# A decoder's cross attention: the router's VectorE work placed ahead of each tile's addition, and beta's product placed in the last tile's step

## The chip, the cores and the metric

The kernel runs on one core of one Trainium2 chip. The core has five engines with a queue each: TensorE (PE, whose weight loads are listed as PEld), VectorE (DVE), ScalarE (ACT), GpSimd (POOL) and SyncE (SP), which here only issues DMAs. Engines wait for one another by semaphores. The metric is the device time of one launch in microseconds (us), as the median of several runs.

## The reference

Six sublayers follow one another on x of 32 x 64 tokens with 256 features, each added to x. Those that matter here:

```python
x = x + _L0_attn_ref(_layernorm(x), ...)
x = x + _L0_xattn_ref(_layernorm(x), ctx_512, Wq, Wkv_expand, Wout)
x = x + _L0_ffn_ref(_layernorm(x), wg, w1, v1, w2)
x = x + _L1_attn_ref(_layernorm(x), W_in, b_in, W_out, b_out, gamma, beta)
...
def _L0_ffn_ref: logits = x @ wg.T; weights, idx = top_k(softmax(logits), 8); weights /= sum(weights)
                 out = sum over the 8 experts of weight * ((silu(x @ w1) * (x @ v1)) @ w2)
def _L1_attn_ref: Xn = _layernorm(X, gamma, beta);  QKV = Xn @ W_in + b_in
```

`beta @ W_in` doesn't depend on x, so the kernel adds it to `b_in` once ("beta's product"). All of it is in fp32 arithmetic or close to it.

## The kernel before, in words

The 2048 tokens lie in SBUF as 16 tiles `X[:, t]` of 128 partitions x 256 fp32 (NT = 16). Four tiles (TG = 4) make a group, and there are four groups (NG). The stages run one behind the other, each in a block in which every engine has its own instruction list, written out by hand; a block ends when all engines have ended.

**Cross attention** (`layer0_cross`, from L1478) is a software pipeline with one step for each tile t. In a step, TensorE does in this order: `turn(t)` (eight transposes of the probabilities, L1663), `score(t + 1)` (L1639, L1653), `turn_z(t + 2)` (transposes of the normed tile, L1612), `mix_values(t)` (L1672), `make_k` and `make_vq(t + 2)` (L1621 to L1632), `turn_out(t)` (L1682), `project(t)` (L1691), and then `extra(t)`. VectorE does: `split_low(t - 1)` (the low halves of two experts' weights, L1879; 1536 columns for an even n of weights, 768 for an odd one), `norm_x(t + 2)` (L1843), `shift(t + 1)` (L1855, L1858), `norm(t)` (L1864, L1868), `build_keys(t + 2)` (L1849) and last `add(t)` (L1874), the addition of the projected tile to X, which waits for `project(t)`. `turn_out(t)` on TensorE waits for `norm(t)`, `turn_z(t + 2)` for `norm_x(t + 2)`, and `score(t + 1)` for `shift(t)`.

Beside this, the stage prepares the first group of the **experts** (the mixture of 32): the **router's** work. In steps 5 to 12 `extra(t)` transposes the router's weights (t = 5) and the four normed tiles `mz` (t = 6 to 9), computes the logits into `turn_ps` (t = 10, L394), and transposes the weights (t = 12, L438). Its VectorE work stands in the step's loop (L1889 to L1913): `find_stats` (four `BN_STATS`, four `BN_AGGR`) in step 4 ahead of `norm`; `norm_tile` (`mz`) in steps 6 to 9 ahead of `norm_x`; `choose` (copies the logits out of PSUM, the eight largest, the mask) in step 11 ahead of `split_low`; `weigh` in step 12 ahead of `split_low`; `low_z` in step 13 ahead of `norm_x`. After the logits, TensorE's `turn_z(13)` waits for `less`, which `choose` raises once the logits are copied out and the largest is subtracted.

SyncE's queue loads the experts' weights in pieces n = 0 to 15, each behind `lows` of piece n - 2; ahead of n = 12 it also loads the weights of the next-but-one stage (`mixer_w.load`: W_in, W_out, b_in, b_out, gamma, beta).

**The experts** (`layer0_experts`, from L1918) go through the four groups, `it` = 0 to 3, with 24 chunks of 128 hidden columns each. For a chunk TensorE does `up` (L2035, twelve matmuls of 512 columns) and `down` of the chunk before the last (L2044). In the last group, ahead of chunk 4, TensorE computes beta's product (`turn_beta`, L2058: two matmuls of 512 and two of 256 columns in fp32, into `aux_ps`); VectorE spreads beta over `moe_beta` at n = 1 (L2160) and adds the product to `b_in` at n = 8 (L2165).

## Time and profile before

| What | Value |
|---|---|
| Median of 3 runs | 1367.62 us (1367.23 to 1371.89) |
| The profiled execution's own time | 1368.65 us |
| Its span, first to last instruction | 1366.8 us |
| PE busy / DVE / ACT / POOL, of the span | 86% / 64% / 45% / 36% |
| Mean granted TensorE clock | 0.928 of full speed |
| Cross attention, first normed tile to the experts' first matmul | 450.4 to 620.5 us |
| Experts | 620.5 to about 1012 us |

Times inside the profile are us from the span's start. In a timeline a row is: start, duration, engine, line, operation, output <- inputs, shapes, and in brackets how long the engine was idle ahead of it and what ended that.
### The profile page before, as it was taken

The numbers are of one execution on the slowest core, as the hardware profiler recorded it, in microseconds if no ns is written. First come the engines' busy times: TensorE is split into PE (matmuls) and PEld (weight loads), VectorE is DVE, ScalarE is ACT, GpSimd is POOL, SyncE is SP. The second block draws the span as 40 slices with busy tenths as digits, with TensorE's granted clock in tenths as the row PEclk, the third lists the DMA queues.
The fourth block names the chain that finished last, engine by engine and source line by source line (L and its number), as shares of the span: only waits on it lengthen the run. The fifth ranks groups of instructions, "written<-read, shape, count | busy, mean of one in ns | idle before, by whom it ended". The sixth has DMA issues, their size and how long they took to land. (4 is left out here: it accounts for less than half of the span.)

```text
span 1366.8 us, 24663 instructions
## 1 busy us (share of the span) xinstructions
PE 1178.5 (86%) x9328; PEld 752.8 (55%) x9336; DVE 868.6 (64%) x1668; ACT 611.2 (45%) x1122; POOL 491.3 (36%) x479
## 2 busy tenths in 40 slices
PE   4688877899997798889999999999977868788776
PEld 2455554565664576764656665656544535555444
DVE  2788873435431467655668667666666867766884
ACT  2577764435422356552332333332334545655553
POOL 4666660022122100002233333333326763342784
PEclk9799996999999689988999999999989989978997
DMA  4113000000000122415122122121200000000000
GB/s 142 35 32 72 1 2 1 1 1 1 1 1 0 36 59 71 117 50 170 57 78 68 57 72 62 63 72 63 71 14 1 1 1 2 2 2 1 4 29 31
DMA packets 53210, 52.75 MB, mean 39 GB/s; under 512 B 26778, under 2 KB 38884, under 8 KB 53092
## 3 DMA queue, kind: packets, MB, share of 16 engines
q1 hardware_dynamic: 52344, 50.90, 12.4%
q8 instruction: 75, 1.23, 0.4%
q10 hardware_dynamic: 748, 0.26, 0.1%
q14 instruction: 43, 0.35, 0.1%
HBM read 48.79 MB, written 2.36 MB: 37 GB/s over the span
## 5 line engine op out<-in xcount | busy, mean ns | idle before, releaser
L2004 POOL TENSOR_TENSOR moe_h_low<-moe_hid,moe_h_high 128x512 f16<-128x512 f32 x96 | 111.9, 1165 | 260.1 <-ACT moe_h_high L2109 259.7
L2109 ACT ACTIVATE moe_h_high<-moe_hid 128x512 f16<-128x512 f32 x96 | 60.4, 630 | 242.2 <-DVE moe_hid L2149 242.2
L2145 DVE SCALAR_TENSOR_TENSOR moe_tmp<-moe_slot_ps,moe_sg 128x512 f32<-128x512 f32 x96 | 66.0, 687 | 93.7 <-PE moe_slot_ps L2035 52.8
L2035 PE MATMUL moe_slot_ps<-moe_z_high,w_high 128*128 128x512 f16 x384 | 115.4, 382 | 2.7 <-DVEq L2132 2.2
L2035 PE MATMUL moe_slot_ps<-moe_z_low,w_high 128*128 128x512 f16 x384 | 115.2, 382 | 0.0
L2035 PE MATMUL moe_slot_ps<-moe_z_high,w_low 128*128 128x512 f16 x384 | 115.1, 382 | 0.0
L2044 PE MATMUL moe_out_ps<-w_high,moe_h_high 128*128 128x256 f16 x384 | 104.7, 273 | 1.0 <-POOL moe_h_low L2004 1.0
L2044 PE MATMUL moe_out_ps<-w_low,moe_h_high 128*128 128x256 f16 x384 | 104.7, 273 | 0.0
L2044 PE MATMUL moe_out_ps<-w_high,moe_h_low 128*128 128x256 f16 x384 | 104.7, 273 | 0.0
L557 POOL TENSOR_TENSOR rr<-rr,cst 128x32 f32<-128x32 f32 x16 | 87.2, 5450 | 2.6 <-issue 0.5
L2149 DVE TENSOR_TENSOR moe_hid<-moe_tmp,moe_spread 128x512 f32<-128x512 f32 x96 | 67.2, 700 | 16.5 <-issue 10.2
L2674 PEld LDWEIGHTS g_out_ps<-g_vk,g_probT 128*64 128x64 f32 x1024 | 36.0, 150 | 55.3 <-ACT g_probT L2738 50.5
L2104 ACT ACTIVATE moe_sg<-moe_slot_ps 128x512 f32<-128x512 f32 x96 | 56.2, 585 | 19.0 <-PE moe_slot_ps L2035 18.8
L2733 ACT ACTIVATE g_prob<-g_prob 128x1024 f32<-128x1024 f32 x32 | 33.8, 1057 | 65.7 <-DVE g_prob L2794 65.7
L2035 PEld LDWEIGHTS moe_slot_ps<-moe_z_high,w_low 128*128 128x128 f16 x384 | 37.8, 99 | 46.1 <-issue 1.4
L2035 PEld LDWEIGHTS moe_slot_ps<-moe_z_low,w_high 128*128 128x128 f16 x384 | 37.8, 98 | 46.0 <-issue 1.1
L2791 DVE TENSOR_REDUCE g_best<-g_score_ps 128x16 f32<-128x1024 f32 x32 | 39.1, 1221 | 34.6 <-PE g_score_ps L2656 34.5
L2674 PE MATMUL g_out_ps<-g_vk,g_probT 128*64 128x18 f32 x1024 | 39.3, 221 | 22.4 <-ACT g_probT L2738 22.2
L1338 ACT ACTIVATE f_sil<-f_chunk_ps 128x512 f32<-128x512 f32 (+1 forms) x56 | 33.1, 593 | 56.1 <-PE f_chunk_ps L1302 35.0
L2035 PEld LDWEIGHTS moe_slot_ps<-moe_z_high,w_high 128*128 128x128 f16 x384 | 37.5, 99 | 30.7 <-issue 4.0
L2044 PEld LDWEIGHTS moe_out_ps<-w_high,moe_h_high 128*128 128x128 f16 x384 | 37.6, 98 | 16.4 <-POOL moe_h_low L2004 2.7
L1429 DVE SCALAR_TENSOR_TENSOR f_unit<-f_chunk_ps,f_sil 128x512 f32<-128x512 f32 (+1 forms) x24 | 16.5, 689 | 46.0 <-ACT f_sil L1338 46.0
(404 smaller groups left out, 3054.5 us busy)
## 6 DMA issues: line engine op xcount, KB each, us to landing
moe_spread<-moe_routes SPq DMA_DIRECT2D x64, 192.0 KB, 2.7
moe_spread<-moe_routes SPq DMA_DIRECT2D x64, 128.0 KB, 2.9
moe_spread<-moe_routes SPq DMA_DIRECT2D x64, 64.0 KB, 2.6
x_up_raw<-in_L_ffn_w_dram SPq DMA_DIRECT2D x16, 192.0 KB, 2.7
x_up_raw<-in_L_ffn_v_dram SPq DMA_DIRECT2D x16, 192.0 KB, 3.3
x_down_raw<-in_L_ffn_w_dram SPq DMA_DIRECT2D x8, 384.0 KB, 3.3
X<-in_x_dram SPq DMA_DIRECT2D x4, 512.0 KB, 9.2
feed_raw<-in_L_attn_mem_w_dram SPq DMA_DIRECT2D x4, 512.0 KB, 6.5
```

Of the source, the lines that this page charges most:

```text
L557: return pool.tensor_tensor(out, out, half, ALU.pow)
L1338: act.activation(sil[0:rows, n % 2, :], chunk_ps[0:rows, b, :], ACT.Silu, scale=1 / W_SCALE).then_inc(curved, 1)
L2004: pool.tensor_tensor(h_low[:, b, :], hid[:, b, :], h_high[:, b, :], ALU.subtract).then_inc(lows, 1)
L2035: i = nc.tensor.matmul(slot_ps[:, b, x, :], ws[:, c, x, chunk_at(n)], zs[:, it % 2, c, :], start=k == 0, stop=k == 3 * C - 1)
L2044: i = nc.tensor.matmul(out_ps[:, j, :], hs[:, b, j * P:(j + 1) * P], ws[:, bass.ds(n, 1), :].rearrange("p a d -> p (a d)"), start=first an ...
L2104: act.activation(sg[:, sb, :], slot_ps[:, sb, 0, :], ACT.Silu, scale=1 / W_SCALE).then_inc(silu, 1)
L2109: act.activation(h_high[:, n % 2, :], hid[:, n % 2, :], ACT.Copy).then_inc(highs, 1)
L2145: dve.scalar_tensor_tensor(tmp[:, b, :], slot_ps[:, b, 1, :], H_SCALE / W_SCALE, sg[:, b, :], ALU.mult, ALU.mult).then_inc(taken, 1)
L2149: dve.tensor_tensor(hid[:, b, :], tmp[:, b, :], spread[:, m % RING, :], ALU.mult).then_inc(fed, 1)
L2674: i = nc.tensor.matmul(out_ps[half, hp * 2 * W:(hp + 1) * 2 * W], probT[:, u % 2, hp, half], vk[:, it * PT + u // 2, pair, b, :, :].rearra ...
L2733: act.activation(prob[:, u % 2, :], prob[:, u % 2, :], ACT.Exp, scale=GD ** -0.5).then_inc(exped, 1)
L2791: dve.tensor_reduce(best[:, u % 2, :], score, AX.X, ALU.max)
```

## The change

In the cross attention, a new function `beside(t)` holds all of the router's VectorE work and is called between `build_keys(t + 2)` and `add(t)`. `find_stats` is taken apart: one `BN_STATS` in each of steps 1 to 4, and `gather_stats` (four `BN_AGGR`) in step 4. `choose` is split into `take_logits` (the copy out of PSUM, in step 11 behind `split_low` and ahead of `norm_x`) and `pick` (the rest, in `beside(11)`). TensorE's `turn_z(13)` waits for `lg_in`, raised by the copy, in place of `less`. Beta's product leaves the experts: in `beside(14)` VectorE spreads beta over the buffer of `mz`; in step 15 TensorE computes the 256-column part ahead of `mix_values(15)` and the 512-column part behind it, both into `score_ps`; `beside(15)` adds them to `b_in` ahead of `add(15)`. `mixer_w.load` stands ahead of n = 10 in place of n = 12.

```diff
+    def take_logits(self, dve, g, ps):
+        dve.wait_ge(self.logits, count(g, 1, 0))
+        return dve.tensor_copy(self.lg[:, :, :], ps[:, 0:TG * E].rearrange("p (j e) -> p j e", e=E))
+
+    def pick(self, dve):
         lg, best, ex, rest = self.lg, self.best, self.ex, self.rest
-        dve.wait_ge(self.logits, count(g, 1, 0))
-        dve.tensor_copy(lg[:, :, :], ps[:, 0:TG * E].rearrange("p (j e) -> p j e", e=E))
-        dve.drain()
         for j in range(TG):
             dve.max(best[:, j, :], lg[:, j, :])
...
-                    if n == 12:
+                    if n == 10:
                         mixer_w.load(nc, sp)
...
                     if t == LOGITS:
-                        pe.wait_ge(route.less, 1)
+                        pe.wait_ge(lg_in, 1)
...
+                def bias_of_beta(a, n):
+                    for c in range(C):
+                        i = nc.tensor.matmul(score_ps[:, a // 512, 0:n], beta[:, c, :], mixer_w.win[:, c, a:a + n], start=c == 0, stop=c == C - 1)
+                    return i
...
+                    if t == NT - 1:
+                        pe.wait_ge(mzready, TG + 1)
+                        bias_of_beta(512, 256)
                     mix_values(t)
+                    if t == NT - 1:
+                        bias_of_beta(0, 512).then_inc(biased, 1)
...
+                def beside(t):
+
+                    if 1 <= t <= TG:
+                        dve.bn_stats(route.st[:, t - 1, :], Xt[:, t - 1, :])
+                    if t == TG:
+                        dve.drain()
+                        route.gather_stats(dve)
+                    if MZ <= t < MZ + TG:
+                        j = t - MZ
+                        if j == 0:
+                            dve.wait_ge(route.rstds, 1)
+                        if j >= 2:
+                            dve.wait_ge(extras, j)
+                        route.norm_tile(dve, mz[:, t % 2, :], Xt, 0, j).then_inc(mzready, 1)
+                    if t == LOGITS + 1:
+                        route.pick(dve)
+                    if t == LOGITS + 2:
+                        route.weigh(dve, 0)
+                    if t == LOGITS + 3:
+                        route.low_z(dve, 0)
+                    if t == NT - 2:
+                        dve.wait_ge(mixer_w.here, 16 * 6)
+                        for c in range(C):
+                            i = dve.tensor_copy(beta[:, c, :], mixer_w.gb[:, 1, c:c + 1].broadcast_to([P, P]))
+                        i.then_inc(mzready, 1)
+                    if t == NT - 1:
+                        dve.wait_ge(biased, 1)
+                        for a, n in ((0, 512), (512, 256)):
+                            b = mixer_w.b_in[:, a:a + n]
+                            dve.tensor_tensor(b, b, score_ps[:, a // 512, 0:n], ALU.add)
...
                 for t in range(NT):
-                    if t == LOGITS + 1:
-                        route.choose(dve, 0, turn_ps)
-                    if t == LOGITS + 2:
-                        route.weigh(dve, 0)
                     if t:
                         split_low(t - 1)
-                    if MZ <= t < MZ + TG:
...
-                        route.norm_tile(dve, mz[:, t % 2, :], Xt, 0, j).then_inc(mzready, 1)
-                    if t == LOGITS + 3:
-                        route.low_z(dve, 0)
+                    if t == LOGITS + 1:
+                        route.take_logits(dve, 0, turn_ps).then_inc(lg_in, 1)
                     if t + 2 < NT:
                         norm_x(t + 2)
                     if t + 1 < NT:
                         shift(t + 1)
-                    if t == TG:
-                        route.find_stats(dve, Xt, 0)
                     norm(t)
                     if t + 2 < NT:
                         build_keys(t + 2)
+                    beside(t)
                     add(t)
...
-                        if not more and n == 4:
-                            turn_beta()
```

What the experts lose besides `turn_beta` are VectorE's two copies at n = 1 and its two additions at n = 8 of the last group.

The order of instructions at the places that the prediction speaks of. First VectorE in step 11 of the cross attention, before, from the addition of step 10 on (`moe_lg` are the logits, `x_z` is the normed tile that `turn_z(13)` waits for):

```order
L1874 TENSOR_TENSOR X<-X,x_ko_ps 128x256
L400 COPY moe_lg<-x_turn_ps 128x128
L403 MAX moe_best<-moe_lg 128x8 x4
L405 TENSOR_TENSOR moe_ex<-moe_lg,moe_best 128x128
L408 MATCH_REPLACE moe_rest<-moe_best,moe_lg 128x32 x4
L410 TENSOR_TENSOR moe_rest<-moe_rest,moe_lg 128x128
L1879 SCALAR_TENSOR_TENSOR w_low<-x_up_raw,w_high 128x4x384
L1843 TENSOR_SCALAR x_z<-X,x_mv,x_rstd 128x256
L1855 TENSOR_REDUCE x_best<-x_score_ps 128x16
```

The same place after the change, on to the addition of step 11:

```order
L1896 TENSOR_TENSOR X<-X,x_ko_ps 128x256
L1901 SCALAR_TENSOR_TENSOR w_low<-x_up_raw,w_high 128x4x384
L407 COPY moe_lg<-x_turn_ps 128x128
L1865 TENSOR_SCALAR x_z<-X,x_mv,x_rstd 128x256
...
L1871 TENSOR_TENSOR x_kbd<-x_ko_ps,tab 128x512
L412 MAX moe_best<-moe_lg 128x8 x4
L414 TENSOR_TENSOR moe_ex<-moe_lg,moe_best 128x128
L417 MATCH_REPLACE moe_rest<-moe_best,moe_lg 128x32 x4
L419 TENSOR_TENSOR moe_rest<-moe_rest,moe_lg 128x128
L1896 TENSOR_TENSOR X<-X,x_ko_ps 128x256
```

Only the copy of the logits still stands ahead of `x_z`; the choosing stands behind the keys (`x_kbd`), ahead of the addition. Second, TensorE's last step, before, from `turn(15)` to the experts' first matmul:

```order
L1663 MATMUL x_probT_ps<-tab,x_prob 128x128 x8
L1672 MATMUL x_out_ps<-x_vk,x_probT 64x34 x16
L1682 MATMUL x_turn_ps<-tab,x_mix 128x128 x2
L1691 MATMUL x_ko_ps<-x_woutT,x_aoT 128x256 x2
L1554 UNCONDITIONAL_BRANCH
L2023 UNCONDITIONAL_BRANCH
L2035 MATMUL moe_slot_ps<-moe_z_high,w_high 128x512 x2
```

And after the change:

```order
L1675 MATMUL x_probT_ps<-tab,x_prob 128x128 x8
L1734 MATMUL x_score_ps<-m_win,x_mz 128x256 x2
L1684 MATMUL x_out_ps<-x_vk,x_probT 64x34 x16
L1734 MATMUL x_score_ps<-m_win,x_mz 128x512 x2
L1694 MATMUL x_turn_ps<-tab,x_mix 128x128 x2
L1703 MATMUL x_ko_ps<-x_woutT,x_aoT 128x256 x2
```

Beta's product (L1734) stands around `mix_values(15)`, ahead of `turn_out(15)` in TensorE's queue; in the experts its four matmuls are gone.

## Rows read from the trace of the kernel before

**Rows 1.** Windows: busy us of PE, PEld, DVE, ACT, POOL; granted clock, DMA, GB/s.

```profile
578.30:585.20 6.90, 6.43 (x24) 4.91 (x23) 2.48 (x8) 3.01 (x8) 0.00 (x0) 0.51 0.26 67
585.20:609.00 23.80, 19.42 (x274) 14.78 (x273) 16.90 (x24) 14.75 (x25) 0.00 (x0) 1.00 0.26 71
609.00:612.50 3.50, 3.20 (x12) 2.39 (x11) 1.97 (x2) 0.27 (x1) 0.00 (x0) 0.51 0.00 0
612.50:615.90 3.40, 1.56 (x34) 1.22 (x34) 0.80 (x3) 1.57 (x3) 0.00 (x0) 1.00 0.00 0
...
620.40:626.10 5.70, 5.61 (x14) 2.00 (x15) 0.21 (x1) 1.55 (x2) 0.14 (x3) 0.50 0.66 198
...
640.00:920.00 280.00, 279.42 (x1744) 170.68 (x1743) 196.15 (x438) 94.87 (x156) 89.94 (x93) 1.00 0.21 66
```

**Rows 2.** Timeline of TensorE, steps 3 to 5: the starts of `turn`.

```profile
502.22 1.04 PE L1663 MATMUL x_probT_ps<-tab,x_prob 128*128 128x128 f32 x8
...
510.23 1.04 PE L1663 MATMUL x_probT_ps<-tab,x_prob 128*128 128x128 f32 x8
...
519.98 1.04 PE L1663 MATMUL x_probT_ps<-tab,x_prob 128*128 128x128 f32 x8
```

**Rows 3.** Timeline of VectorE, step 4.

```profile
515.51 1.40 DVE L382 BATCH_NORM_STATS2 moe_st<-X 128x6 f32<-128x256 f32 x4
516.98 0.38 DVE L385 BATCH_NORM_AGGREGATE moe_mv<-moe_st 128x2 f32<-128x6 f32 x4
...
520.18 0.42 DVE L1874 TENSOR_TENSOR X<-X,x_ko_ps 128x256 f32<-128x256 f32 x1 [1.28 <-PE x_ko_ps L1691]
```

**Rows 4.** Timeline of VectorE, step 11.

```profile
571.78 0.29 DVE L400 COPY moe_lg<-x_turn_ps 128x128 f32<-128x128 f32 x1 [1.28 <-PE x_turn_ps L394]
...
573.71 0.29 DVE L410 TENSOR_TENSOR moe_rest<-moe_rest,moe_lg 128x128 f32<-128x128 f32 x1
574.08 1.76 DVE L1879 SCALAR_TENSOR_TENSOR w_low<-x_up_raw,w_high 128x1536 f16<-128x1536 f32 x1
575.75 0.41 DVE L1843 TENSOR_SCALAR x_z<-X,x_mv,x_rstd 128x256 f32<-128x256 f32 x1
```

**Rows 5.** Timeline of TensorE, steps 11 to 14: `turn`, `turn_z(13)`, `turn_out(14)`.

```profile
571.58 1.07 PE L1663 MATMUL x_probT_ps<-tab,x_prob 128*128 128x128 f32 x8
576.26 0.41 PE L1612 MATMUL x_turn_ps<-tab,x_z 128*128 128x128 f32 x2 [1.87 <-issue]
...
583.90 1.66 PE L1663 MATMUL x_probT_ps<-tab,x_prob 128*128 128x128 f32 x8
...
592.98 1.04 PE L1663 MATMUL x_probT_ps<-tab,x_prob 128*128 128x128 f32 x8
...
601.68 1.04 PE L1663 MATMUL x_probT_ps<-tab,x_prob 128*128 128x128 f32 x8
607.80 0.44 PE L1682 MATMUL x_turn_ps<-tab,x_mix 128*128 128x128 f32 x2 [2.30 <-DVEq L1870]
```

**Rows 6.** Timeline of VectorE, steps 12 and 13: first and last of `weigh`; `low_z`.

```profile
584.48 0.28 DVE L420 TENSOR_TENSOR moe_ex<-moe_rest,moe_ex 128x128 f32<-128x128 f32 x1
...
585.45 0.29 DVE L426 TENSOR_TENSOR moe_wt<-moe_ex,moe_sm 128x128 f32<-128x128 f32 x1
...
594.75 1.22 DVE L433 TENSOR_TENSOR moe_z_low<-moe_zT,moe_z_high 128x1024 f16<-128x1024 f32 x1
```

**Rows 7.** Timeline, experts' last group: beta's product and TensorE's next matmul.

```profile
927.63 2.75 PE L2058 MATMUL moe_aux_ps<-m_win,moe_beta 128*128 128x512 f32 x8
...
930.21 0.59 PE L2035 MATMUL moe_slot_ps<-moe_z_high,w_high 128*128 128x512 f16 x2
```

**Rows 8.** Timeline of TensorE, step 15: `mix_values`, `turn_out`, `project`.

```profile
613.31 1.13 PE L1672 MATMUL x_out_ps<-x_vk,x_probT 128*64 128x34 f32 x32 [1.11 <-ACT x_probT L1786]
615.34 0.44 PE L1682 MATMUL x_turn_ps<-tab,x_mix 128*128 128x128 f32 x2 [0.91 <-DVEq L1870]
...
616.25 2.08 PE L1691 MATMUL x_ko_ps<-x_woutT,x_aoT 128*128 128x256 f32 x4 [0.47 <-ACT x_aoT L1792]
```

**Rows 9.** Windows: the stage's start, columns as in rows 1.

```profile
455.50:486.20 30.70, 25.95 (x165) 18.79 (x166) 9.81 (x27) 10.95 (x23) 2.81 (x2) 0.50 0.00 1
```

More of the change, by code:

```diff
@@ L383, in find_stats, with gather_stats @@
         dve.drain()
+        self.gather_stats(dve)
+    def gather_stats(self, dve):
         for j in range(TG):
@@ L1541, in layer0_cross @@
         mz = sc.sb("x0_mz", [P, 2, D])
-        mzready, extras, extra_in = s("mz"), s("extras"), s("extra_in")
+        mzready, extras, extra_in, lg_in = s("mz"), s("extras"), s("extra_in"), s("lg_in")
+        beta = mz[:, :, 0:P]
+        biased = s("biased")
         WG, MZ, LOGITS, WEIGHTS = 5, 6, 10, 12
@@ L1972, in layer0_experts @@
         q_blk = sc.sb("moe_q_blk", [P, 2, QN // MXB])
-        beta = sc.sb("moe_beta", [P, C, P])
         late_stats, late_rstds = att.late_stats, att.late_rstds
-        folded, biased = s("folded"), s("biased")
         with nc.Block() as block:
@@ L2051, in turn_z @@
                     turn_tiles(nc, aux_ps[:, :, :], z, K["ident"]).then_inc(turned, 1)
-                def turn_beta():
-                    pe.wait_ge(folded, 1)
-                    pe.wait_ge(wt_in, NG)
-                    for a, n in ((0, 512), (512, 256)):
-                        for c in range(C):
-                            i = nc.tensor.matmul(aux_ps[:, a // 512, 0:n], beta[:, c, :], mixer_w.win[:, c, a:a + n], start=c == 0, stop=c == C - 1)
-                    i.then_inc(biased, 1)
                 def begin(it):
@@ L2155, in fold @@
                 def fold(n):
-                    wout, b_in, gb = mixer_w.wout, mixer_w.b_in, mixer_w.gb
-                    if n == 1:
-                        dve.wait_ge(mixer_w.here, 16 * 6)
-                        for c in range(C):
-                            i = dve.tensor_copy(beta[:, c, :], gb[:, 1, c:c + 1].broadcast_to([P, P]))
-                        i.then_inc(folded, 1)
-                    if n == 8:
-                        dve.wait_ge(biased, 1)
-                        for a, m in ((0, 512), (512, 256)):
-                            dve.tensor_tensor(b_in[:, a:a + m], b_in[:, a:a + m], aux_ps[:, a // 512, 0:m], ALU.add)
+                    wout, gb = mixer_w.wout, mixer_w.gb
                     if n == 10:
```

8 lines of the change are left out of this document (3 added, 5 removed).

## The prediction

> **What bounds the kernel now.** I read the windows of busy time and granted clock first, then the timeline of the cross attention engine by engine, and last the experts' last group.
>
> In the experts TensorE is busy 279.42 of 280 us at its upper level, 2.4 GHz [rows 1]: whatever leaves its queue there leaves the time. In the cross attention a step without router work takes 8.01 us from one `turn` to the next (502.22 to 510.23) [rows 2]. In it TensorE waits for little; VectorE idles 1.28 us ahead of `add(t)`, for `project(t)` [rows 3]. That gap is VectorE's only sizeable one in each step, and whatever stands anywhere else on VectorE can reach TensorE. It does so in three steps:
> - Step 4 lasts 9.75 us (510.23 to 519.98) [rows 2]; four `BN_STATS` and four `BN_AGGR`, 515.51 to 517.36 [rows 3], stand ahead of `norm(4)`, for which `turn_out(4)` waits.
> - Step 11 lasts 12.32 us (571.58 to 583.90), and `turn_z(13)` is late by 1.87 [rows 5], because VectorE chooses from 571.78 to 574.00, then splits 1536 columns in 1.76, and only then, at 575.75, makes the normed tile [rows 4]. Behind the stall TensorE's granted clock falls to its lower level, 1.2 GHz, from 578.3 to 585.2 [rows 1].
> - Step 13 lasts 8.70 us (592.98 to 601.68) [rows 5]; `low_z`, 1.22, stands ahead of the normed tile [rows 6].
>
> **The change part by part.** Against the profiled execution's 1368.65 us, which is 1.03 above the median of the runs (1367.62):
>
> 1. *Step 4's statistics.* Four pieces of 0.35 (1.40 / 4) go into the gaps of steps 1 to 4, in step 4 with 0.38 of aggregation and a drain: some 0.9 at most in a gap of 1.28 [rows 3]. Step 4 falls to 8.01: **-1.74**. GpSimd's power for the router starts some 1.5 us later, and is first needed two steps on.
> 2. *Steps 6 to 9, `mz`.* The same kind of instruction on the same shape as `x_z`, 0.41 [rows 4], in the gap of 1.28, and over before `project` ends, behind which TensorE transposes it. **0**; were the gap gone, 0.41 a step. Before, it cost little, since VectorE had slack ahead of the scores.
> 3. *Step 11's choosing.* Ahead of `x_z(13)` stay `split_low` (1.76) and the copy (0.29); without the 1.9 us of choosing the tile is ready before `score(12)` ends, so the stall of 1.87 goes. The low spell behind it should go too; then step 11 is 8.01 instead of 12.32: **-4.31**. `pick` takes some 1.9 (572.1 to 574.00) in a gap of 1.28, so `add(11)` is 0.6 late. Behind it are queued `split_low(11)` with 768 columns, half the work of step 11's, and `norm_x(14)`; both have that much slack, and `turn_z(14)` stays on time. ScalarE's exponential, which waits for `pick`'s subtraction, comes behind ScalarE's four copies of the values, later still.
> 4. *Step 12.* `turn(12)` ran at the lower level, 1.66 against 1.04: -0.62 [rows 5]. `weigh` takes 1.26 (584.48 to 585.74) [rows 6] and now fills the gap of 1.28 to its end, while TensorE's transposes of the weights follow `project(12)` directly; I take 0.3 of wait there (bounds 0, if it just fits, and 1.26, if it starts when TensorE is ready). Together **-0.3**.
> 5. *Step 13.* `low_z`, 1.22, fits in 1.28: 8.70 goes to 8.01, **-0.69**.
> 6. *The experts.* The four matmuls held TensorE from 927.63 to 930.21 [rows 7]: **-2.58**. Up to there it has no idle time, so all of it counts. VectorE loses two copies and two additions in that group, off the path.
> 7. *Step 15.* By columns the 2.58 is 0.86 for the 256 part and 1.72 for the 512 part. The 256 part runs in the 1.11 us for which `mix_values(15)` waited for ScalarE's copy [rows 8]: hidden at the upper level; at the lower 1.72, of which 0.61 isn't. The 512 part stands ahead of `turn_out(15)`, which waited 0.91 for VectorE [rows 8]: 0.81 late at the upper level, 2.53 at the lower (3.44 - 0.91). So the bounds are +0.8 and **+3.1**. On the other side, `project(15)` took 2.08 at the lower level [rows 8]; with TensorE kept busy ahead of it, it may run at the upper one, where it takes half: -1.0. I take **0**, as the stretch in which most of it falls, 612.5 to 615.9, was granted 1.00 [rows 1]. VectorE's two additions to `b_in`, 0.42 for 256 columns like the addition to X [rows 3], so at most 1.3 for 768, run while TensorE and ScalarE do `turn_out` and `project`, some 2.5 us.
> 8. *The experts' start.* From 620.4 to 626.1 TensorE ran at the lower level [rows 1], about 2.6 us lost (5.61 busy at half rate, beside 0.2 us for the rest). The product keeps TensorE busier just before, but the end of the block leaves it idle as today. Bounds 0 and -2.6; I take **0**, as the idle of 2.30 ahead of `turn_out(14)` [rows 5], the nearest one, was also followed by a lower level, 609.0 to 612.5 [rows 1].
> 9. *The loads.* SyncE issues the six DMAs of the next-but-one stage two pieces earlier, and pieces 10 and 11 come behind them in its queue. SyncE waits there for VectorE's `split_low` anyway, and a piece has about a step of 8 us ahead of its use: **0**. Spreading beta in `beside(14)` is two copies of 128 columns, under 0.41 each by `x_z` [rows 4], in front of an addition that waits for `project(14)`: 0.
>
> Sum: -1.74 - 4.31 - 0.3 - 0.69 - 2.58 = **-9.6 us**, that is 1359.0 for an execution like the profiled one, and 1358.0 for the median. 0.5% of the time, about what a measurement of this kernel tells from no change, is 6.8 us: the line to "faster" is 1360.8.
>
> **The rivals.**
>
> *A: the low spell in step 11 or 12 comes anyway.* The gaps of TensorE that remain in every step might be enough for the clock to fall. Then parts 3 and 4 give the stall alone: 2.4 + 0.6 less, so 1361.0. For it: after the fall in step 11 nothing else in the trace shows which part of the stretch decided. Against it: from 585.2 to 609.0, three steps with the same small gaps, TensorE was busy 19.42 of 23.80 us and was granted 1.00 throughout [rows 1], and 0.65 more of wait in step 13 didn't change that. The Trainium skill's page "TensorE: Matmul & The Clock Gate", section "A second HAM failure mode: psum-queue depth-cycling", says that frequent short idles between groups of matmuls are enough for the clock to go back and forth; by that rule this rival's time holds, and the trace of these three steps does not agree with it. Chance 0.13.
>
> *B: step 15 runs at the lower level.* The idle of 2.30 in step 14 stays [rows 5], and behind it the clock fell for 3.5 us [rows 1]. If it stays down through the beta product, part 7 costs 3.1: 1361.1. It decides by whether the level rises before the 512-column part, as it did at 612.5. Chance 0.17.
>
> *C: slower.* The place is the cross attention's end and the experts' start, the mechanism a lower level that doesn't end. Beta's products put fp32 work where the clock is already low, and the spell could then last like the one at this stage's start: 30.7 us at 0.50 with TensorE busy 25.95 [rows 9]. In the experts every us of it costs half a us. It is slower than before once the spell there is longer than the present 5.7 us by 19; at 19 + 14 more it passes the 0.5%; with a spell of 60 us, twice that row, it is 1358.0 + 27 + 3.1 = 1388. Against it: the experts' dense matmuls ended the spell within 5.7 us [rows 1]. Chance 0.02.
>
> *D: the gap isn't free.* If `add(t)` must not be late, the pieces in ten steps cost what they cost before, and only the experts' 2.58 and the stall of step 11 remain: 1367.6 - 2.6 - 1.9 = 1363.1. For it: `split_low`, `norm_x` and the next load all follow `add(t)` in VectorE's queue. Against it: a wait of 1.28 stood there in a plain step [rows 3], and all pieces but `pick` are shorter. Chance 0.06.
>
> **How the numbers follow.** My forecast, -9.6, has 0.62. Its own range runs from 1355.0 (part 8 at -2.6 and some of the -1.0 of part 7) to 1360.0 (part 7 at +0.8, part 4 with 1.26 of wait). A and B lie at 1361, D at 1363. The range from 1354.8 to 1362.2 takes in the forecast, A and B with half a us of spread on each side, and leaves out C, most of D and the tails of the forecast. Faster by over 0.5% (under 1360.8): 0.60 of the forecast, 0.11 of A and B, which lie at the line, together 0.71. Slower by over 0.5%: C, 0.02. The rest, 0.27, is within 0.5%.
>
> **What would show it.** In the changed profile, step 4 (from `turn` to `turn`) is near 8.0, step 11 near 8 and TensorE's clock 1.00 from step 1 to step 14; `turn_z(13)` has no wait. `add(11)` is the only addition that VectorE and not `project` holds up. In step 12 the transposes of the weights wait 0 to 0.4 for `weigh`. In the experts' last group chunk 4 follows without the 2.58. In step 15 the rows of the product show its price: 0.86 and 1.72 or twice that. The prediction is wrong if a lower level shows between steps 5 and 13, if the additions to X have lost their wait for `project` in plain steps, or if ScalarE waits for a piece of weights behind the earlier load.

## The result, and the profile after

The changed kernel's median is 1363.68 us (1359.92 to 1365.21, 9 runs), beside 1370.41 (1364.04 to 1375.69) for the kernel before in the same runs: a ratio of 0.9951, 95% interval 0.9934 to 0.9969. So it is faster, by 6.7 us of the 9.6 that were summed, which is just under 0.5%, and the time lies above the predicted range. The kernel before is itself 2.8 us above the 1367.62, the median of three runs, from which the forecast was counted. The profiled execution took 1364.09 us, its span is 1362.3, and the mean granted clock 0.922, which is lower than before (0.928).

In the cross attention and at the experts' start, the windows of the changed kernel (columns as in [rows 1]):

```profile
482.10:597.50 115.40, 106.49 (x1387) 82.71 (x1386) 86.75 (x143) 75.11 (x148) 1.21 (x2) 1.00 0.32 88
597.50:604.30 6.80, 6.04 (x18) 4.41 (x18) 2.63 (x5) 2.53 (x4) 0.00 (x0) 0.50 0.00 0
604.30:611.10 6.80, 4.45 (x43) 2.65 (x42) 2.99 (x6) 0.75 (x3) 0.13 (x2) 1.00 0.00 0
611.10:614.50 3.40, 3.12 (x8) 1.20 (x9) 0.00 (x0) 1.50 (x2) 0.21 (x4) 0.50 0.45 158
614.50:640.00 25.50, 25.50 (x150) 14.40 (x148) 16.06 (x35) 6.92 (x13) 8.11 (x8) 1.00 0.70 206
```

The spell that step 11 had in [rows 1] is gone: the granted clock is 1.00 from step 1 until 597.5, late in step 14. The timeline of TensorE in the changed kernel, for [rows 2, 5, 8]: the `turn`s of steps 3 to 5 and 11 to 15, `turn_z(13)` at 569.72, and from 597.78 on the end of the stage.

```profile
499.88 1.04 PE L1675 MATMUL x_probT_ps<-tab,x_prob 128*128 128x128 f32 x8
...
507.90 1.04 PE L1675 MATMUL x_probT_ps<-tab,x_prob 128*128 128x128 f32 x8
...
515.92 1.04 PE L1675 MATMUL x_probT_ps<-tab,x_prob 128*128 128x128 f32 x8
...
566.99 1.07 PE L1675 MATMUL x_probT_ps<-tab,x_prob 128*128 128x128 f32 x8
569.72 0.44 PE L1624 MATMUL x_turn_ps<-tab,x_z 128*128 128x128 f32 x2
...
575.04 1.04 PE L1675 MATMUL x_probT_ps<-tab,x_prob 128*128 128x128 f32 x8
...
583.64 1.04 PE L1675 MATMUL x_probT_ps<-tab,x_prob 128*128 128x128 f32 x8
...
591.65 1.04 PE L1675 MATMUL x_probT_ps<-tab,x_prob 128*128 128x128 f32 x8
...
597.78 0.69 PE L1694 MATMUL x_turn_ps<-tab,x_mix 128*128 128x128 f32 x2 [2.30 <-DVEq L1892]
598.95 2.08 PE L1703 MATMUL x_ko_ps<-x_woutT,x_aoT 128*128 128x256 f32 x4 [0.47 <-ACT x_aoT L1814]
600.81 1.92 PE L1675 MATMUL x_probT_ps<-tab,x_prob 128*128 128x128 f32 x8
602.52 1.91 PE L1734 MATMUL x_score_ps<-m_win,x_mz 128*128 128x256 f32 x4
604.36 1.13 PE L1684 MATMUL x_out_ps<-x_vk,x_probT 128*64 128x34 f32 x32
605.42 1.98 PE L1734 MATMUL x_score_ps<-m_win,x_mz 128*128 128x512 f32 x4
607.24 0.38 PE L1694 MATMUL x_turn_ps<-tab,x_mix 128*128 128x128 f32 x2
608.09 1.13 PE L1703 MATMUL x_ko_ps<-x_woutT,x_aoT 128*128 128x256 f32 x4 [0.47 <-ACT x_aoT L1814]
...
611.38 1.01 PE L2074 MATMUL moe_slot_ps<-moe_z_high,w_high 128*128 128x512 f16 x2 [2.16 <-DVEq L2161]
```

Steps 4, 11 and 13 have become 8.02, 8.05 and 8.01 us long; step 12 has 8.60 and step 14 9.16. `turn_z(13)` waits for nothing. The idle of 2.30 in front of `turn_out(14)` stands as it did, and the lower level now begins there: `project(14)`, `turn(15)` and the 256-column part of beta's product take about twice their time, the 512-column part and `project(15)` are at the upper level again.

VectorE's timeline in the changed kernel, in steps 4, 11, 12 and 13 (for [rows 3, 4, 6]):

```profile
514.74 0.42 DVE L1906 BATCH_NORM_STATS2 moe_st<-X 128x6 f32<-128x256 f32 x1
515.23 0.38 DVE L388 BATCH_NORM_AGGREGATE moe_mv<-moe_st 128x2 f32<-128x6 f32 x4
516.12 0.42 DVE L1896 TENSOR_TENSOR X<-X,x_ko_ps 128x256 f32<-128x256 f32 x1 [0.51 <-PE x_ko_ps L1703]
...
573.86 0.46 DVE L412 MAX8 moe_best<-moe_lg 128x8 f32<-128x32 f32 x4
...
575.41 0.29 DVE L419 TENSOR_TENSOR moe_rest<-moe_rest,moe_lg 128x128 f32<-128x128 f32 x1
575.78 0.42 DVE L1896 TENSOR_TENSOR X<-X,x_ko_ps 128x256 f32<-128x256 f32 x1
...
582.84 0.29 DVE L435 TENSOR_TENSOR moe_wt<-moe_ex,moe_sm 128x128 f32<-128x128 f32 x1
583.26 0.42 DVE L1896 TENSOR_TENSOR X<-X,x_ko_ps 128x256 f32<-128x256 f32 x1
...
590.48 1.22 DVE L442 TENSOR_TENSOR moe_z_low<-moe_zT,moe_z_high 128x1024 f16<-128x1024 f32 x1
591.86 0.42 DVE L1896 TENSOR_TENSOR X<-X,x_ko_ps 128x256 f32<-128x256 f32 x1 [0.16 <-PE x_ko_ps L1703]
```

The number in brackets shows how much of the gap is left: 0.51 in step 4, 0.16 in step 13, none in steps 11 and 12. `project(11)` ended at 575.20 (574.09 + 1.11), so `pick` holds `add(11)` up by 0.58.

So the edited stages did what they should. Set beside each other, stage by stage in the two profiled executions (us; a stage ends at the last TensorE instruction of its last kind):

| Stage | before | after | difference |
|---|---|---|---|
| to the first normed tile of the cross attention | 450.4 | 452.5 | +2.1 |
| from there to step 3 | 51.8 | 47.4 | -4.4 |
| step 3 to the experts' first matmul | 118.3 | 111.5 | -6.8 |
| experts | 391.4 | 387.3 | -4.1 |
| mixer | 83.9 | 82.9 | -1.0 |
| **grouped attention** | **167.0** | **175.2** | **+8.2** |
| quantised feed-forward | 99.8 | 101.3 | +1.5 |

The two edited rows gain 10.9. The largest other difference is in a stage that the change doesn't touch, the second layer's grouped attention. The same stage in the windows, first of the kernel before, then of the changed one:

```profile
1095.80:1262.80 167.00, 132.99 (x1633) 86.73 (x1630) 115.64 (x207) 88.21 (x116) 64.53 (x73) 0.87 0.01 1
```

```profile
1081.60:1256.80 175.20, 141.93 (x1633) 92.74 (x1631) 115.64 (x207) 88.62 (x116) 64.49 (x73) 0.81 0.01 1
```

TensorE has the same 1633 rows, VectorE is busy for the same 115.64 us, and TensorE for 8.9 more, at a mean granted clock of 0.81 in place of 0.87. It does the same work for longer at the lower level.

### The profile page after: what moved, and what is told of

Same layout as the page of the kernel before. It is cut to its first block and busy times, and to the rows that moved or that the text cites. A ratio compares the mean times of both kernels' runs of the same rounds, so it can differ in the third digit from the quotient of the medians.

```text
span 1362.3 us, 24669 instructions
## 1 busy us (share of the span) xinstructions
PE 1182.9 (87%) x9336; PEld 754.4 (55%) x9336; DVE 869.9 (64%) x1668; ACT 610.8 (45%) x1122; POOL 492.7 (36%) x479
## 5 line engine op out<-in xcount | busy, mean ns | idle before, releaser
L2684 PE MATMUL g_probT_ps<-tab,g_prob 128*128 128x128 f32 x256 | 44.7, 331 | 3.4 <-POOLq L2620 3.4
L2676 PE MATMUL g_score_ps<-g_kbd,g_qT 64*64 64x512 f32 x256 | 46.4, 807 | 0.7 <-POOL g_kbd L2604 0.7
```

Of the source, the lines that this page charges most:

```text
L2676: i = nc.tensor.matmul(score_ps[half, u % 2, r, :], qT[rows, u // 2 % 2, u % 2, half], kbd[rows, u // 2 % 2, b, :, :].rearrange("p h k -> ...
L2684: i = nc.tensor.transpose(probT_ps[:, hp // 4, hp % 4 * P:(hp % 4 + 1) * P], prob[:, u % 2, hp * P:(hp + 1) * P], ident)
```

## The experiments

Three theories. **1**: the 8.2 us are chance between executions. **2**: the edit itself slows the stages behind, by what it leaves for them. **3**: where the lower level falls in the grouped attention depends on when that stage starts, and any edit in front moves that. All ratios are against the kernel before, with 95% intervals.

### The two kernels once more

> The kernel before, unchanged, as a control. Stages by marks of the trace: cross attention from the fourth tile's turn to the experts' first matmul (118.3 us in the first trace of before, 111.5 in that of the change), experts to their last down (391.4, 387.3), mixer to its last projection (83.9, 82.9), grouped attention to its last output matmul (167.0, 175.2). Theory 1 (chance of TensorE's clock behind the experts): the grouped attention lands somewhere between 165 and 176, more than 2 us away from 167.0 in this or another run of the same program; the cross attention stays at 118 +- 1.5. Theory 2 (the change itself slows the grouped attention): it stays at 167 +- 1.5. Time: ratio 1.000 +- 0.003 for both.

> The changed kernel, unchanged, as a control. Theory 1 (chance): cross attention 111.5 +- 1 and experts 387.5 +- 1.5 again, since these are the change's own; the grouped attention not at 175.2 again but anywhere between 165 and 176. Theory 2: grouped attention at 175 +- 1.5 again. Time: ratio 0.994 to 0.996 for both.

The kernel before: 1369.76 us, ratio 0.9998 [0.9984, 1.0013], grouped attention 167.1 after 167.0. The changed kernel: 1360.57, 0.9937 [0.9922, 0.9953], 111.1 in the cross attention, experts 387.1, grouped attention 172.4 after 175.2. The difference between the kernels comes back in these four profiles, 167.0 and 167.1 against 175.2 and 172.4, which speaks against chance alone. But 172.4 is 2.8 away from 175.2 and outside theory 2's 175 +- 1.5: the stage does differ between executions of one kernel, and the runs of one kernel spread over up to 17 us.

### Each half alone

The router's moves alone (beta's product as before; TensorE waits for the copy by a higher count of a semaphore that is there), and beta's product alone, as in the change:

```diff
-                        pe.wait_ge(route.less, 1)
+                        pe.wait_ge(extra_in, TG + 2)
...
+                        route.take_logits(dve, 0, turn_ps).then_inc(extra_in, 1)
...
+                    beside(t)
```

```diff
+                    if t == NT - 1:
+                        pe.wait_ge(mzready, TG + 1)
+                        bias_of_beta(512, 256)
                     mix_values(t)
+                    if t == NT - 1:
+                        bias_of_beta(0, 512).then_inc(biased, 1)
...
-                        if not more and n == 4:
-                            turn_beta()
```

> Only the router's pieces are moved; beta's product stays in the experts and the loads stay ahead of piece 12. Theory 1: cross attention from 118.3 to about 110.6 (steps 4, 11, 12, 13 give 1.7, 4.3, 0.5, 0.7 and the mz steps 0.5; steps 14 and 15 as before), experts unchanged at 391 +- 1.5 with 2.6 of beta's product in it; time ratio 0.994 to 0.996. Theory 2 (something in the change slows the stages behind): the same cross attention, and a grouped attention at 175 again.

> Only beta's product and the loads are moved; the router's work stays where it was. Theory 1: experts from 391.4 to about 388 (2.6 of the product, up to 1.3 more if their start finds the upper clock earlier), cross attention from 118.3 to 118 to 120, as step 15 pays 0.4 to 1.5 for the product; time ratio 0.997 to 0.9995. Theory 2: the grouped attention at 175 if it is this part that slows it, 167 if not.

Neither timed faster: 1.0011 [0.9993, 1.0030] and 1.0005 [0.9986, 1.0023]. In their own stages both gained in their profiles: the router's half took 112.2 in the cross attention (-6.1), beta's 388.2 in the experts (-3.2). The router's half had its grouped attention at 176.0 and the rest at 101.9; beta's half had 167.1 and 99.9 in its profiled execution, which was among its fastest (1365.9, where its runs go up to 1377.1). Both expected times missed: two halves that gain in front show no gain at the end.

### Work that only shifts the start

4, 8 or 12 matmuls of 512 columns whose result nobody reads, in the experts' last group: 0.86, 1.72 and 2.59 us of TensorE. They stand in the changed kernel at chunk 4, in the kernel before at chunk 12, where they also wait for a drain of VectorE behind its additions to `b_in`. In the profiles the experts grow by some 0.8, 1.7 and 2.5 us, which is the matmuls and nothing else. The cut shows the changed kernel with 4:

```diff
+                        if not more and n == 4:
+                            pe.wait_ge(wt_in, NG)
+                            for _ in range(4):
+                                nc.tensor.matmul(aux_ps[:, 0, :], w13[0][:, 0, 0, chunk_at(4)], z_high[:, it % 2, 0, :], start=True, stop=True)
```

> The changed kernel with 4 matmuls of 512 columns more ahead of chunk 4 of the experts' last group (their result is not read): TensorE has no idle time there, so all later stages start 0.86 us later and nothing else changes. The first four runs showed the grouped attention at 167.0, 167.1 and 167.1 in before, before_again and beta_only, and at 175.2, 172.4 and 176.0 in after, after_again and router_only. Theory 3 (how the grouped attention meets TensorE's changes of clock depends on when it starts; each kernel starts it at another time): the grouped attention moves with the pad, here 168 to 177, away from 174 by more than 1.5 us for at least two of the three pads. Theory 2 (something that the router's edit leaves in the program itself slows it): 172 to 176 whatever the pad, and the time 0.86 us above that of the change.

> As after_pad4 with 8 matmuls, 1.72 us. Theory 3: the grouped attention somewhere else in 165 to 177 than with 4 or 12. Theory 2: 172 to 176, and the time 1.7 us above that of the change.

> As after_pad4 with 12 matmuls, 2.59 us: the place of beta's product is filled with as much work as it took before. Theory 3: the grouped attention near 167 again, as the stage then starts at about the same distance behind TensorE's last change of clock as in before; the time is 4 us below that of the change although work was added (ratio 0.990 to 0.993). Theory 2: 172 to 176, the time 2.6 us above the change (ratio 0.996 to 0.998).

> The kernel before, without any part of the change, with 4 matmuls of 512 columns more ahead of chunk 12 of the experts' last group (their result is not read): the stages behind start 0.86 us later. Theory 3 (where the grouped attention meets TensorE's changes of clock depends on its start): the grouped attention leaves 167.0 and 167.1 by more than 1.5 us, most likely upwards to 170 to 176, and the time grows by 3 to 9 us for 0.86 us of work (ratio 1.002 to 1.007). If the slower grouped attention belongs to the router's edit: it stays at 167 +- 1, and the time at 0.9 us above before (ratio 1.000 to 1.001). The cross attention stays at 118.2 by both.

> As before_pad4 with 8 matmuls, 1.72 us. Theory 3: the grouped attention somewhere else in 165 to 177. If it belongs to the router's edit: 167 +- 1, and a ratio of 1.001 to 1.0015.

| Kernel | Ratio | Grouped attention, us (one execution) |
|---|---|---|
| changed + 4 | 0.9962 [0.9936, 0.9988] | 171.5 |
| changed + 8 | 0.9914 [0.9899, 0.9930] | 165.3 |
| changed + 12 | 0.9944 [0.9919, 0.9968] | 171.2 |
| before + 4 | 1.0031 [1.0006, 1.0055] | 175.5 |
| before + 8 | 1.0038 [1.0017, 1.0059] | 175.2 |

The stage in the windows of the changed kernel with 8 matmuls more, and of the kernel before with 4 more:

```profile
1086.20:1251.50 165.30, 130.17 (x1631) 85.17 (x1631) 115.60 (x207) 88.04 (x116) 64.52 (x73) 0.89 0.01 1
```

```profile
1098.20:1273.70 175.50, 141.98 (x1633) 92.29 (x1630) 115.73 (x207) 88.69 (x116) 64.39 (x73) 0.82 0.01 1
```

This decides against theory 2: the kernel before, with nothing of the change in it and 0.86 us of work more, gets the changed kernel's long grouped attention, and the changed kernel with 1.72 us more loses it and is faster than without. Over the runs the kernel before is 4.7 us slower with 4 and with 8 matmuls more, by the medians; with 4, the lower end of the interval, 0.8 us, is no more than the work itself. What follows 0.86 or 1.72 us of shift isn't monotonic, and my expectations of single values (12 matmuls near 167) missed.

Theory 3 needs a correction too, for the start alone doesn't decide: the stage starts at 1096.0 us in the kernel before, at 1096.7 with 8 matmuls more, and takes 167.0 and 175.2. What goes with its time is where the granted clock first falls in it, counted from the end of the mixer's last projection (1096.0 us in the kernel before and 1081.9 in the changed one; the stage's windows above begin 0.2 and 0.3 earlier). Windows of the kernel before, up to that fall, and of the changed one, from that fall on:

```profile
1095.80:1110.80 15.00, 8.50 (x45) 5.46 (x42) 10.92 (x31) 5.30 (x11) 6.66 (x14) 1.00 0.00 1
```

```profile
1095.80:1112.90 17.10, 13.10 (x81) 7.05 (x84) 9.67 (x26) 8.01 (x11) 13.19 (x17) 0.50 0.00 1
```

| First fall behind the stage's start, us | Profiles | Grouped attention, us |
|---|---|---|
| 14.7 to 14.8 | before, its repetition, beta's half, and two kernels below (stall filled; product in step 14) | 167.0 to 167.1 |
| 15.0 | changed + 8 | 165.3 |
| 13.8 to 14.4 | changed, its repetition, changed + 12, before + 4, before + 8 | 171.2 to 175.5 |
| 8.8 | changed + 4, and a kernel below (only `choose` split) | 171.3 to 171.5 |
| 15.5 | router's half | 176.0 |

Different kernels with the fall at the same place take the same time (167.0 at 14.7 to 14.8, 171.4 at 8.8, 175.2 at 13.9), and two executions of the changed kernel, with it at 13.9 and 13.8, take 175.2 and 172.4. So by these profiles an edit in front acts on this stage by moving it against the clock's changes of level. The runs suggest that the two don't meet in the same way in every execution of one kernel. Of the ten runs of changed + 4, three took 1357.4 to 1361.3 us, at mean granted clocks of 0.930 to 0.933, and seven 1365.7 to 1374.6, at 0.914 to 0.925; the profile is one of the three.

Why this stage can be moved so easily, the timeline of TensorE in the kernel before shows, at the end of its stretch at 1.00 and at the next fall (rows between are left out):

```profile
1194.66 1.11 PE L2674 MATMUL g_out_ps<-g_vk,g_probT 128*64 128x18 f32 x32 [0.22 <-ACT g_probT L2738]
...
1199.08 1.11 PE L2674 MATMUL g_out_ps<-g_vk,g_probT 128*64 128x18 f32 x32 [1.27 <-ACT g_probT L2738]
...
1204.49 1.11 PE L2674 MATMUL g_out_ps<-g_vk,g_probT 128*64 128x18 f32 x32 [2.04 <-ACT g_probT L2738]
...
1207.30 1.99 PE L2656 MATMUL g_score_ps<-g_kbd,g_qT 64*64 64x512 f32 x8 [0.57 <-POOL g_kbd L2584]
```

And two windows of it, ahead of that fall and behind it:

```profile
1141.00:1206.00 65.00, 50.66 (x772) 34.39 (x773) 51.42 (x83) 38.60 (x52) 24.45 (x25) 1.00 0.01 2
1206.40:1220.00 13.60, 13.03 (x109) 8.06 (x106) 7.79 (x11) 6.69 (x10) 4.79 (x5) 0.50 0.00 1
```

TensorE waits for ScalarE by 0.2 to 2.04 us at most units, and behind the wait of 2.04 the level fell. Before it, 65 us with waits of up to 1.35 were granted 1.00. A section of the Trainium skill's page "TensorE: Matmul & The Clock Gate", "A second HAM failure mode: psum-queue depth-cycling", says that frequent short idles between groups of matmuls let the clock go back and forth; this stage, with TensorE busy 132.99 of 167.00 us and 0.87 granted, agrees with it as a whole, its 65 us at 1.00 do not.

### The edited stages over many runs

To take the chance of the last stages out, the last two sublayers (grouped attention and quantised feed-forward) are left out, and X is stored behind the mixer:

```diff
-                    if 4 in parts:
-                        layer1_grouped(nc, top, T, X, ctx, K, att, quantised)
-                    if 5 in parts:
-                        layer1_quantised(nc, top, X, K, quantised, tiles(out), stored, att)
+                    head = top.sem("head")
+                    with nc.Block() as block:
+                        @block.sync
+                        def _(sp):
+                            for g in range(NG):
+                                sp.dma_start(tiles(out)[:, g * TG:(g + 1) * TG, :], X[:, g, :, :]).then_inc(head, 16)
+                            sp.wait_ge(head, 16 * NG)
```

> Kernel before without its last two sublayers (the grouped attention and the quantised feed-forward are left out; X is stored behind the mixer). It is the yardstick for the other three. By the trace of the kernel before, the last two sublayers take some 267 of its 1366.8 us, so about 1100 with the store. If the runs of a kernel spread mostly in the grouped attention, these agree more closely than the 12 us over which the full kernel's runs spread.

> Changed kernel without the last two sublayers. Theory 3 (the edited stages gain at least what was summed, and the grouped attention gives part of it back by its start time): the median is 9 to 12 us below that of before_head (in the traces cross attention -6.8, experts -4.1, mixer -1.0). The rival, that the stages in front keep over the runs only what the full kernel shows: 6 to 7 us below.

> Only the router's work moved, beta's product as in the kernel before; the last two sublayers left out. Theory 3: 5 to 8 us below before_head (in the trace cross attention -6.1, experts -0.3), though the full kernel with this part alone timed 1.0011 of the kernel before. The rival, that this part alone gains nothing in front: 0 to 1 below.

> Only beta's product moved, the router's work as in the kernel before; the last two sublayers left out. Theory 3: 2.5 to 4 us below before_head (in the trace experts -3.2), though the full kernel with this part alone timed 1.0005. The rival, that it gains nothing in front: 0 to 1 below. If the parts add, after_head's gain is the sum of this one's and router_head's.

| Without the last two sublayers | Median, us | Against the first row |
|---|---|---|
| kernel before | 1115.64 (1113.84 to 1118.60) | |
| changed kernel | 1104.05 (1103.03 to 1107.32) | -11.6 |
| router's moves alone | 1107.44 (1106.71 to 1112.44) | -8.2 |
| beta's product alone | 1112.59 (1109.67 to 1117.35) | -3.1 |

Over 5 or 6 runs each, the front of the program gains 11.6 us; its halves gain 8.2 and 3.1, and add up to 11.3. By the spread of the runs each gain is uncertain by some 3 us either way. (The first row, expected at about 1100, took 1115.64; all four store X in the same way.) With the last two sublayers behind them the same three edits gained 6.7 (8.8 the second time: 1369.37 to 1360.57), nothing and nothing. So by the medians the last two sublayers took back 3 to 5 us of the change, and all of either half. Clear of the spread this is for the router's half, which at the end gained 1 us at most (the interval above begins at 0.9993); for beta's half it is not shown by the runs, and for the whole change only just.

### Why step 11's clock fell

One execution each. First the stall of step 11 is kept, but filled: eight fp32 matmuls (sixteen records) in front of `turn_z(13)`, ahead of the wait for `less`, in the kernel before. Then `choose` alone is split, as in the change, and everything else of the router stays:

```diff
+                        for _ in range(4):
+                            for c in range(C):
+                                nc.tensor.matmul(out_ps[:, c * P:(c + 1) * P], wkT[:, c * P:(c + 1) * P], cT[:, LOGITS + 3, :], start=True, stop=True)
                         pe.wait_ge(route.less, 1)
```

```diff
-                    if t == LOGITS + 1:
-                        route.choose(dve, 0, turn_ps)
...
+                    if t == LOGITS + 1:
+                        route.take_logits(dve, 0, turn_ps).then_inc(extra_in, 1)
...
+                    if t == LOGITS + 1:
+                        route.pick(dve)
```

> The kernel before with eight fp32 matmuls of 128 columns more (make_k(13) four times over, into a PSUM tile that is free there) in TensorE's queue ahead of the wait of turn_z(13): the wait for VectorE stays, TensorE works through it. If the idle of 1.87 us brought the lower level: no low spell in steps 11 and 12, step 11 takes 9.7 to 10.2 instead of 12.3, step 12 8.4 to 8.6, the cross attention 115.3 +- 0.7. If the level falls there for another reason: step 11 takes 12 to 12.5 and the low spell stays.

> The kernel before with step 11 alone changed: the logits are copied out behind split_low, turn_z(13) waits for that copy, and the choosing stands ahead of the addition. If the stall of 1.87 us was all that held step 11 up and the low spell behind it was its consequence: step 11 takes 8.05 instead of 12.3 and step 12 8.4 to 8.6 instead of 9.1, with TensorE at its upper level from step 4 to step 13; steps 4 (9.75) and 13 (8.7) as before; the cross attention 113.3 +- 0.7 instead of 118.2. If the low spell comes anyway (rival A): step 11 10.2 to 10.8, cross attention 115.5 to 117.

TensorE in the filled kernel, and a window over steps 12 to 14 of it:

```profile
571.72 2.05 PE L1718 MATMUL x_out_ps<-x_cT,x_wkT 64*128 64x128 f32 x16
573.70 0.44 PE L1612 MATMUL x_turn_ps<-tab,x_z 128*128 128x128 f32 x2
```

```profile
577.00:604.00 27.00, 21.77 (x290) 16.63 (x289) 18.36 (x28) 16.77 (x33) 0.00 (x0) 1.00 0.23 67
```

With 2.05 us of work in the place of the wait, the tile is no earlier, and the lower level doesn't come: step 11 takes 10.03 in place of 12.32, the cross attention 115.8 in place of 118.3. So the idle brought the lower level. The other profiles fit: all seven of kernels that keep the stall unfilled have a spell at 0.50 in steps 11 and 12, and none of the ten with all of the router's moves has one from step 2 to step 13. Steps 12 and 13 of the filled kernel still have waits of 0.39 and 0.64 in front of `turn_z`, at 1.00; the rule of the Trainium skill's section named above doesn't show there, as it didn't in [rows 1]. The whole program took 1360.07 us in its one run, and 1369.50 with only `choose` split, beside 1370.65 for the kernel before; single runs say little here.

With only `choose` split, VectorE and TensorE in step 12 (a timeline, then a window):

```profile
581.17 0.42 DVE L1880 TENSOR_TENSOR X<-X,x_ko_ps 128x256 f32<-128x256 f32 x1
581.51 0.28 DVE L426 TENSOR_TENSOR moe_ex<-moe_rest,moe_ex 128x128 f32<-128x128 f32 x1
...
583.55 0.41 DVE L1849 TENSOR_SCALAR x_z<-X,x_mv,x_rstd 128x256 f32<-128x256 f32 x1
```

```profile
584.02 0.44 PE L1618 MATMUL x_turn_ps<-tab,x_z 128*128 128x128 f32 x2 [0.81 <-DVE x_z L1849]
```

```profile
586.10:592.90 6.80, 6.33 (x23) 4.54 (x22) 2.53 (x6) 2.94 (x9) 0.00 (x0) 0.50 0.03 10
```

Step 11 is 8.05, but step 12 is 12.13: `pick` makes `add(11)` late, `weigh` still stands behind it ahead of `split_low`, the tile is 0.81 late, and 2.1 us behind the end of that wait the level falls. The cross attention takes 118.3, as before. Of the router's moves, the split of `choose` and the move of `weigh` paid only together in these profiles. The expected gain of the split alone missed.

### Beta's product in step 14's idle

```diff
                     if t == NT - 1:
-                        pe.wait_ge(mzready, TG + 1)
-                        bias_of_beta(512, 256)
+                        bias_of_beta(512, 256).then_inc(biased, 1)
                     mix_values(t)
-                    if t == NT - 1:
-                        bias_of_beta(0, 512).then_inc(biased, 1)
+                    if t == NT - 2:
+                        pe.wait_ge(mzready, TG + 1)
+                        pe.wait_ge(q_in, NT)
+                        pe.wait_ge(v_in, NT)
+                        bias_of_beta(0, 512)
```

The 512-column part goes into `vq_ps`, and VectorE spreads beta one step earlier.

> The changed kernel with the 512-column part of beta's product in step 14, in front of the transposes that wait 2.3 us for VectorE, and only the 256-column part in step 15 ahead of mix_values(15); beta is spread one step earlier. If step 15 pays for the 512 part (11.2 us from turn(15) to the experts' first matmul would be 10.6 in the change, 10.2 before) and the idle of 2.3 us is what lets the clock fall in step 14: step 14 stays near 8.0 to 9.2, turn(15) and project(14) run at the upper level, and from turn(14) to the experts' first matmul it takes 16.5 to 18.5 us instead of 19.7. If the fall comes anyway: 19 to 20.5. The stages behind move with the start as theory 3 says; by theory 2 the grouped attention stays at 172 to 176.

> The version with the 512-column part of beta's product in step 14's idle, without the last two sublayers. Theory 3: it keeps what its trace showed in front, 3.2 us in the cross attention beside after_head's, against which the experts took 1.2 longer: so 2 to 3.5 us below after_head's 1104.05, and the rest of the full version's lead over the changed kernel (1352.93 against 1360 to 1364) came from where its last two sublayers start. The rival, that it gains all of that lead in front: 7 or more below.

TensorE at the end of its cross attention:

```profile
598.20 1.98 PE L1735 MATMUL x_vq_ps<-m_win,x_mz 128*128 128x512 f32 x4
600.57 0.44 PE L1694 MATMUL x_turn_ps<-tab,x_mix 128*128 128x128 f32 x2 [0.39 <-DVEq L1895]
601.48 1.13 PE L1703 MATMUL x_ko_ps<-x_woutT,x_aoT 128*128 128x256 f32 x4 [0.47 <-ACT x_aoT L1817]
602.45 1.04 PE L1675 MATMUL x_probT_ps<-tab,x_prob 128*128 128x128 f32 x8
603.32 1.03 PE L1735 MATMUL x_score_ps<-m_win,x_mz 128*128 128x256 f32 x4
...
610.84 1.01 PE L2077 MATMUL moe_slot_ps<-moe_z_high,w_high 128*128 128x512 f16 x2 [2.16 <-DVEq L2164]
```

The product fills the idle of 2.30 but for 0.39, no lower level follows (`project(14)` 1.13 in place of 2.08), and from `turn(14)` to the experts it takes 16.4 us in place of 19.7 (19.2 to 19.3 in the changed kernel's other profiles). Some of that is lost again: the lower level now lies over the experts' start, 609.5 to 616.3, and the experts take 1.2 us longer. The whole: 1352.93 us, ratio 0.9876 [0.9854, 0.9897], faster than both kernels. Without the last two sublayers: 1102.27 us, 0.8027 of the full kernel before [0.8002, 0.8051], beside 0.8056 [0.8034, 0.8078] for the changed kernel. That is 1.8 by the medians and 4.0 by the ratios, whose intervals overlap, so its own lead is some 2 to 4 us of the 8 to 11 that the full version has over the changed kernel; the rest goes with a grouped attention at 167.0 and a quantised feed-forward at 96.3 in its profile.

## Why the prediction was wrong

**Which step failed.** Two did. The first is the base of the sum: it was hung on 1367.62, the median of three runs that spread over 4.7 us, with half a us of spread on each side. Over nine runs the kernel before took 1370.41, and 1369.4 to 1371.5 in the later sets. So 2.8 of the 5.7 us between 1358.0 and the measured 1363.68 belong to the kernel before and not to the change; counted from 1370.41, the sum would have given 1360.8, and the range 1357.6 to 1365.0. The changed kernel's second median, 1360.57, lies in the range even as it stands.

The second is in the sum, for the other 2.9 us (0.8 in the second set). It set a term for each edit, and none for the stages behind the experts: it took for granted that they keep their time. The kernels without the last two sublayers, and the pads, show that they don't: the front gained 11.6 (some 3 either way), where 9.6 was summed, and by the medians 3 to 5 us went back behind it. In the profiles the place is the grouped attention, which no edit touches, and the cost is TensorE's lower level there. Neither the range nor a rival held that case; C, the only one that made the kernel slower, looked for a lower level that lasts in the experts. D's 1363.1 is next to the measured time by luck: its mechanism did not come.

By the terms of the sum, measured in the two profiled executions:

- *Part 1*, step 4: -1.73, -1.74 forecast. *Part 5*, step 13: -0.69, as forecast.
- *Part 2*, `mz`: -0.5 over steps 7 to 9 (8.32, 8.58, 8.33 became 8.24, 8.23, 8.24), 0 forecast. The slack ahead of the scores didn't hide all of it.
- *Part 3*, step 11: -4.27, -4.31 forecast. That the clock's fall hangs on the idle is shown by the filled stall, and so is what is wrong with **rival A**: no lower level came in steps 5 to 13. The delay of `add(11)`, 0.58, is the 0.6 that was worked out.
- *Part 4*, step 12: -0.48, -0.3 forecast.
- *Part 6*: the experts are 4.1 shorter; 2.58 of it is the product. *Part 8*: some 1.2 of the rest is an earlier end of the lower level there, 3.1 us behind the experts' first matmul (611.4 to 614.5) in place of 5.6 (620.5 to 626.1), at half the rate; it was taken as 0 between the bounds 0 and -2.6, and thus mis-sized.
- *Part 7*, step 15: from `turn(15)` to the experts 10.57 in place of 10.21, and 10.17 the second time, so +0.4 and 0; 0 was forecast. **Rival B** had its condition half fulfilled: the level was low through the 256-column part, 1.91, and back for the 512-column part, 1.98. From its start to the next row's this one took 1.82; 1.72 was forecast from the columns.
- Step 14, which no term names, became 0.56 longer, 8.60 to 9.16: the lower level begins at 597.5, behind the idle of 2.30, and takes in `project(14)`.
- **Rival D** falls: the gap was free, as the plain steps of 8.0 us show. Part 9 stands as far as these rows tell: no step waits for weights.

**What stays open.** That work in front moves the grouped attention between 165 and 176 us is shown, and that its time goes with the place of the first fall; which edit puts the fall where, and in which of a kernel's executions, the runs don't tell, and why the waits in its rows bring the fall there is only argued. Where the gain of beta's half was lost no profile shows. The -4.4 ahead of step 3 is an earlier end of the lower level at the start of the cross attention. The router's half alone, the filled stall and beta's product without the last two sublayers show it too, the changed kernel's second profile doesn't, and nothing was edited ahead of it; I take it for chance. An edit that fills the grouped attention's waits was not tried.

## What to carry to other kernels

Ask of every stage behind an edit whether its clock is steady: where TensorE waits at most units and the granted clock stands between its levels, a shift of the start by 1 or 2 us cost or gave 4 to 5 us over the runs here and up to 10 in a profile, as much as the edit, so a forecast needs a term of both signs for it, and an edit is judged by the program cut off ahead of that stage. Hang a forecast on as many runs of the kernel before as its spread asks for: three were too few for a range of 7 us. Work that is needed anyway and put into a wait of 2 us paid twice here, for its own time and for the lower level that didn't follow, less what a later spell took back. When VectorE's work is moved behind the tile that TensorE waits for, move all of it: here one piece left behind took up the stall again a step later.

## What the hardware showed unexpectedly

- An execution's pattern of lower levels shifts with the program: in the kernel before and in its repetition the spells of the cross attention and of the grouped attention begin 1.7 to 1.8 us apart, as the stages do, and the grouped attention takes 167.0 and 167.1. Yet with 0.86 us of matmuls more in the experts the stage's first fall came at 14.4 us in place of 14.8, and it took 175.5.
- The wait ahead of a fall can be short: 0.81 us in step 12 with only `choose` split, 2.30 in step 14. The waits of 0.39 and 0.64 in the filled kernel had none behind them, and neither had 1.35 in the grouped attention of the kernel before (1166.0): a wait's length alone doesn't tell.
- Full-precision matmuls of beta's product cost about the same at the two places: 1.03 and 1.98 us by their rows at the upper level for 256 and 512 columns, 3.0 together, beside 2.75 for the one row in the experts, which the next matmul follows 2.58 behind its start.
